# Narrow attentions: score banks apart from a ring of single banks for maxima, weighted sums in one block

## What was changed

Scores get four banks of their own, one pair for lanes 0 and 1 and one for lanes 2 and 3; a score pair waits for the exponential that read the same pair a step before. Banks 4 to 6 become a ring of single banks that the maxima of each lane and all feeds take in turn, and bank 7 holds the weighted sum. Each lane's maxima have a matmul, a signal and a reduction of their own, in the lane order 2, 3, 0, 1. Both halves of a weighted sum are issued behind the maxima of the slot. VectorE takes a feed ahead of the maxima of its slot, no longer between them.

```diff
+LANE_ORDER = (2, 3, 0, 1)
...
-    RING, PRING, CTXB, XB = 3, 3, 6, 7
-    ring, xs = [], []
+    RING, RINGB, PRING, CTXB = 3, 4, 3, 7
+    ring = []
     for m_now, s_now, x_now in slots:
-        first, rest = s_now[0:1], s_now[1:]
-        ring += [("s", 2 * n) for n in first] + [("m", 2 * m) for m in m_now]
-        ring += [("s", 2 * n + 1) for n in first] + [("m", 2 * m + 1) for m in m_now]
-        ring += [("s", 2 * n + p) for n in rest for p in range(2)]
+        ring += [("m", n, l) for n in m_now for l in LANE_ORDER]
         if x_now is not None:
-            xs.append(x_now)
-    number = {entry: e for e, entry in enumerate(ring)}
-    x_number = {entry: e for e, entry in enumerate(xs)}
+            ring.append(x_now)
+    number = {name: e for e, name in enumerate(ring)}
...
-        def pair(entry):
-            e = number[entry] % RING
-            return ps[:, 2 * e:2 * e + 2, :]
+        def pair(n, p):
+            return ps[:, 2 * p:2 * p + 2, :]
+
+        def bank(name):
+            return ps[:, RINGB + number[name] % RING, :]
...
 
                     e = number[name]
                     if e >= RING:
-                        who, n = ring[e - RING]
-                        out = exped if who == "s" else max_out
-                        pe.wait_ge(out.sem, out.base + n + 1)
-                    return pair(name)
+                        before = ring[e - RING]
+                        took = took_a if by_act(before) else took_v
+                        pe.wait_ge(took.sem, took.base + taken_like(before))
+                    return bank(name)
 
                 def score(n, p):
 
                     u, j, c, t, q0, m = s_piece(n)
-                    out, b = entry(("s", 2 * n + p)), j % 2
+                    out, b = pair(n, p), j % 2
+                    if n >= 1:
+                        pe.wait_ge(exped.sem, exped.base + 2 * n + p - 1)
...
-                def maxima(n, x):
+                def maxima(n, l):
 
                     u, j, c, tile, kc, m = m_piece(n)
-                    out, b, p = entry(("m", 2 * n + x)), j % 2, 1 - x
-                    if x == 0 and (n == 0 or m_steps[n - 1][0] != u):
-                        named = [y for y in xs if y[0] == "build" and y[2] == j and (y[3] <= c if y[1] == "k" else y[3] == c)]
+                    out, b = entry(("m", n, l)), j % 2
+                    if l == LANE_ORDER[0] and (n == 0 or m_steps[n - 1][0] != u):
+                        named = [y for y in ring if y[0] == "build" and y[2] == j and (y[3] <= c if y[1] == "k" else y[3] == c)]
                         pe.wait_ge(built.sem, built.base + 2 * max(nth(y) for y in named))
                     source = main if kind == "a" else pure
                     masked = kc == c
-                    for i, l in enumerate((2 * p, 2 * p + 1)):
-                        mm = nc.tensor.matmul(out[:, i, 0:m], source["q"][rows(l), b, tile * P:(tile + 1) * P],
-                                              source["k"][rows(l), b, kc * BANK:kc * BANK + m], start=True,
-                                              stop=not masked, tile_position=(LANE * l, 0))
-                    if masked:
-                        for i in range(2):
-                            mm = nc.tensor.matmul(out[:, i, m - P:m], w["identb"][:, :], w["mask_qk"][:, :], start=False,
-                                                  stop=True)
-                    mm.then_inc(max_in.sem, 1)
+                    mm = nc.tensor.matmul(out[:, 0:m], source["q"][rows(l), b, tile * P:(tile + 1) * P],
+                                          source["k"][rows(l), b, kc * BANK:kc * BANK + m], start=True,
+                                          stop=not masked, tile_position=(LANE * l, 0))
+                    if not masked:
+                        mm.then_inc(given.sem, 1)
+
+                def mask_maxima(n, l):
+
+                    u, j, c, tile, kc, m = m_piece(n)
+                    if kc == c:
+                        nc.tensor.matmul(bank(("m", n, l))[:, m - P:m], w["identb"][:, :], w["mask_qk"][:, :],
+                                         start=False, stop=True).then_inc(given.sem, 1)
+
+                def two_maxima(n, lanes):
+
+                    for l in lanes:
+                        maxima(n, l)
+                    for l in lanes:
+                        mask_maxima(n, l)
...
                 def feed(name):
 
-                    e = x_number[name]
-                    if e >= 1:
-                        took = took_a if by_act(xs[e - 1]) else took_v
-                        pe.wait_ge(took.sem, took.base + taken_like(xs[e - 1]))
+                    out = entry(name)
                     if name[0] == "tanh":
                         side, c = name[1:]
-                        mm = nc.tensor.matmul(ps[:, XB, :], wq if side == "q" else wk, XN[:, chunk(c)], start=True, stop=True)
+                        mm = nc.tensor.matmul(out, wq if side == "q" else wk, XN[:, chunk(c)], start=True, stop=True)
...
-                    mm.then_inc(x_in.sem, 1)
+                    mm.then_inc(given.sem, 1)
...
                     for n in s_now[0:1]:
                         score(n, 0)
                     for n in m_now:
-                        maxima(n, 0)
-                    for n in behind[0:1]:
-                        apply(n, 0)
+                        two_maxima(n, LANE_ORDER[0:2])
                     for n in s_now[0:1]:
                         score(n, 1)
                     for n in m_now:
-                        maxima(n, 1)
+                        two_maxima(n, LANE_ORDER[2:4])
                     for n in behind[0:1]:
+                        apply(n, 0)
                         apply(n, 1)
                     for n in behind[1:]:
                         apply(n, 0)
...
-                    nc.scalar.activation(pr[:, n % PRING, p, :, 0:m], pair(("s", 2 * n + p))[:, :, 0:m], ACT.Exp,
+                    nc.scalar.activation(pr[:, n % PRING, p, :, 0:m], pair(n, p)[:, :, 0:m], ACT.Exp,
...
-                def reduce_pair(n, x):
+                def take_maxima(n, lanes):
 
                     u, j, c, tile, kc, m = m_piece(n)
-                    p = 1 - x
-                    dve.wait_ge(max_in.sem, max_in.base + 2 * n + x + 1)
-                    nc.vector.tensor_reduce(pmax[:, u % 2, 2 * p:2 * p + 2, tile - CH * c, kc], pair(("m", 2 * n + x))[:, :, 0:m],
-                                            AX.X, ALU.max).then_inc(max_out.sem, 1)
+                    for l in lanes:
+                        dve.wait_ge(given.sem, given.base + number["m", n, l] + 1)
+                        nc.vector.tensor_reduce(pmax[:, u % 2, l, tile - CH * c, kc:kc + 1], bank(("m", n, l))[:, 0:m],
+                                                AX.X, ALU.max).then_inc(took_v.sem, 1)
 
                 def join_maxima(u):
 
                     c = units[u][1]
...
                 for s, (m_now, s_now, x_now) in enumerate(slots):
-                    for n in m_now:
-                        reduce_pair(n, 0)
                     if s and slots[s - 1][2] is not None and not by_act(slots[s - 1][2]):
                         take(slots[s - 1][2])
                     for n in m_now:
-                        reduce_pair(n, 1)
+                        take_maxima(n, LANE_ORDER)
                         if n == last_m[m_steps[n][0]]:
                             join_maxima(m_steps[n][0])
```

More of the change, by code:

```diff
@@ L451, in narrow_attention @@
         wq, wk, wv = (w["a_in"][:, E * n:E * (n + 1)] for n in range(3))
-        taken, m_row = slice(0, 3), 3 * D
+        copies, m_row = slice(0, 3), 3 * D
     else:
         wq, wk, wv = w["b_q"][:, :], w["b_k"][:, :], w["b_v"][:, :]
-        taken, m_row = slice(0, 4, 2), 2 * D
+        copies, m_row = slice(0, 4, 2), 2 * D
     wo = w[f"{kind}_out"]
@@ L462, in pattern @@
         return w["n_pat"][:, n:n + 1]
-    RING, PRING, CTXB, XB = 3, 3, 6, 7
-    ring, xs = [], []
+    RING, RINGB, PRING, CTXB = 3, 4, 3, 7
+    ring = []
     for m_now, s_now, x_now in slots:
-        first, rest = s_now[0:1], s_now[1:]
-        ring += [("s", 2 * n) for n in first] + [("m", 2 * m) for m in m_now]
-        ring += [("s", 2 * n + 1) for n in first] + [("m", 2 * m + 1) for m in m_now]
-        ring += [("s", 2 * n + p) for n in rest for p in range(2)]
+        ring += [("m", n, l) for n in m_now for l in LANE_ORDER]
         if x_now is not None:
-            xs.append(x_now)
-    number = {entry: e for e, entry in enumerate(ring)}
-    x_number = {entry: e for e, entry in enumerate(xs)}
+            ring.append(x_now)
+    number = {name: e for e, name in enumerate(ring)}
     def by_act(name):
         return name[0] in ("v", "tanh", "build")
+    taken, of_kind = {True: 0, False: 0}, {}
+    taken_count, kind_count = {}, {}
+    for name in ring:
+        taken[by_act(name)] += 1
+        of_kind[name[0]] = of_kind.get(name[0], 0) + 1
```

(66 more changed lines are left out.)

4 lines of the change are left out of this document (2 added, 2 removed).

## The computation

```python
q, k, v = jnp.split(x @ in_proj_w.T + in_proj_b, 3, axis=-1)   # 16 heads of 8
scores = jnp.einsum('bqhd,bkhd->bhqk', q, k) * d ** (-0.5)
scores = jnp.where(_mask(s)[None, None], -jnp.inf, scores)     # mask: j > i
attn = jax.nn.softmax(scores, axis=-1)
ctx = jnp.einsum('bhqk,bkhd->bqhd', attn, v).reshape(b, s, e)
return ctx @ out_proj_w.T + out_proj_b
# the second one adds to the scores, before the mask:
QJ = jnp.einsum('bhid,hde->bhie', jnp.tanh(Q), J_attn)
scores = scores + lambda_attn * jnp.einsum('bhie,bhje->bhij', QJ, jnp.tanh(K))
```

## Baseline

| | |
|---|---|
| median of 3 runs | 3665.86 us (3655.5 to 3668.29) |
| profiled execution: its own time, its span | 3671.32 us, 3669.5 us |
| granted TensorE clock, mean | 0.834 |
| busy in the whole span | PE 3306.1, DVE 2376.1, ACT 2072.2, POOL 1479.9 us |
| busy in 400 to 600 us (first narrow attention) | PE 174.80, DVE 135.32, ACT 121.78, POOL 49.78 us |
| busy in 1000 to 1200 us (second narrow attention) | PE 192.63, DVE 117.12, ACT 117.80, POOL 40.44 us |
| maxima reductions of the two, first and last start | 54.7 and 1340.1 us |
| exponentials of the two, first and last start | 77.1 and 1395.5 us |

### Profiler output for the unedited kernel

One profiled execution on the slowest core, in us unless ns is written; L12 is line 12 of the kernel. 1 busy time (PEld: TensorE's weight loads), 2 busy tenths in 40 slices (PEclk: granted clock), 3 DMA queues, 4 the chain that ended last, 5 costly groups with the idle time before them and its releaser, 6 DMA issues. The chain is left out here.

```text
span 3669.5 us, 47026 instructions
## 1 busy us (share of the span) xinstructions
PE 3306.1 (90%) x18432; PEld 1142.6 (31%) x18432; DVE 2376.1 (65%) x2983; ACT 2072.2 (56%) x2719; POOL 1479.9 (40%) x1018
## 2 busy tenths in 40 slices
PE   6889989878999899688888876999999999999997
PEld 3323323423333234111111143333333333333324
DVE  3676573236555742799999965766666667666635
ACT  2556556324665563699999932555555555545553
POOL 3544510022112000000000001888888888888891
PEclk7889788878999888555555576999999999999998
DMA  2000000000000000212111001000000001000000
GB/s 95 24 24 24 13 1 1 0 1 1 1 1 1 1 1 1 54 13 20 13 19 14 7 1 28 17 15 15 15 15 15 15 15 29 15 15 15 15 1 12
DMA packets 52510, 53.64 MB, mean 15 GB/s; under 512 B 41473, under 2 KB 42625, under 8 KB 51778
## 3 DMA queue, kind: packets, MB, share of 16 engines
q1 hardware_dynamic: 49698, 41.18, 5.9%
q0 software_dynamic: 2592, 9.44, 0.8%
HBM read 25.44 MB, written 4.19 MB: 8 GB/s over the span
## 5 line engine op out<-in xcount | busy, mean ns | idle before, releaser
L1736 POOL TENSOR_TENSOR wi_acc<-wi_acc,wi_pr 128x1024 f32<-128x1024 f32 x448 | 1053.3, 2351 | 148.5 <-ACT wi_pr L1930 100.7
L829 DVE TENSOR_REDUCE na_pmax<-ps 128x2 f32<-128x1024 f32 (+3 forms) x640 | 672.0, 1063 | 451.1 <-PE ps L658 229.1
L1930 ACT ACTIVATE wi_pr<-ps,d_undo 128x1024 f32<-128x1024 f32 x512 | 561.9, 1112 | 591.1 <-PE ps L1766 557.4
L1985 DVE TENSOR_REDUCE wi_pmax<-ps 128x1 f32<-128x512 f32 x1024 | 659.0, 686 | 352.5 <-PE ps L1808 351.8
L787 ACT ACTIVATE na_pr<-ps,n_undo 128x1024 f32<-128x1024 f32 (+3 forms) x640 | 617.4, 985 | 397.5 <-PE ps L639 229.8
L1194 PE MATMUL ps<-di_qs,di_ks 72*128 72x512 bf16 x1024 | 528.9, 621 | 84.4 <-ACT ps L1222 28.2
L1205 DVE TENSOR_REDUCE di_m_head<-ps 128x1 f32<-128x1024 f32 x512 | 580.7, 1224 | 13.9 <-PE ps L1194 13.9
L1222 ACT ACTIVATE ps<-ps,di_m_head 128x1024 f32<-128x1024 f32 x512 | 557.1, 1091 | 21.6 <-DVE di_m_head L1205 21.6
L1780 PE MATMUL ps<-wi_pr,wi_v 128*64 128x512 f32 x2048 | 494.4, 603 | 1.2 <-ACT wi_pr L1930 1.2
L683 PE MATMUL ps<-na_pr,na_vs 128*32 128x256 f32 (+1 forms) x4608 | 379.6, 416 | 10.7 <-ACT na_us L779 10.0
L1763 PE MATMUL ps<-wi_qq,wi_kk 128*128 128x512 f16 x1024 | 309.9, 384 | 6.6 <-ACT wi_pr L1930 5.7
(11 more groups left out here) (342 smaller groups left out, 3489.2 us busy)
## 6 DMA issues: line engine op xcount, KB each, us to landing
wi_qq<-wi_high SPq DMA_DIRECT2D x32, 256.0 KB, 4.3
bf_tu<-f_up POOLq DMA_DIRECT2D x9, 512.0 KB, 4.8
bf_td<-f_down POOLq DMA_DIRECT2D x9, 512.0 KB, 5.6
di_qs<-dq_parts SPq DMA_DIRECT2D x144, 32.0 KB
di_ks<-dk_parts SPq DMA_DIRECT2D x144, 32.0 KB
wi_kh<-wi_high SPq DMA_DIRECT2D x16, 256.0 KB, 3.1
wi_kk<-wi_high SPq DMA_DIRECT2D x16, 256.0 KB, 4.8
wi_kk<-wi_low SPq DMA_DIRECT2D x16, 256.0 KB, 4.7
```

Source lines behind the costliest of these rows:

```text
L829: nc.vector.tensor_reduce(pmax[:, u % 2, 2 * p:2 * p + 2, tile - CH * c, kc], pair(("m", 2 * n + x))[:, :, 0:m], AX.X, ALU.max).then_inc(m ...
L1736: nc.gpsimd.tensor_tensor(part, so_far, pr[:, n % RING, :], ALU.add).then_inc(summed.sem, 2 if t == 1 else 1)
L1930: nc.scalar.activation(pr[:, n % RING, :], ps[:, slot(n):slot(n) + 2, :].rearrange("p a b -> p (a b)"), ACT.Exp, scale=w["d_undo"][:, inde ...
L1985: nc.vector.tensor_reduce(pmax[:, 2 * j + n:2 * j + n + 1], bank(e + n), AX.X, ALU.max).then_inc(took_v.sem, 1)
```

## A guess before measuring

No engine was taken as full in the narrow attentions; TensorE, issuing in order, came nearest. Terms -75 - 20 + 65 = -30 us gave 3636 us, 8 times in 10 within 3560 to 3715.

## Timing with the edit

The changed kernel takes 3693.35 us (median of 5 runs, 3686.91 to 3716.12) beside 3665.96 us for the kernel before (5 runs), 27 us slower by the medians. The profiled execution took 3693.35 us, with a span of 3691.6 us.

What follows compares the result with a forecast made beforehand.

Steps and rivals of the forecast that it cites:

- The weighted sums in one block: Narrow attentions, TensorE: joining two halves of a weighted sum saves at most 54 us over 256 joins; counted as -20 us.
- Exponentials no longer holding the banks of the maxima: Narrow attentions: TensorE's 148 us of waits at the maxima for ScalarE go; half counted as gained, -75 us.
- Splitting 640 reductions into 1280: Maxima reductions on VectorE: each split adds 0.15 us, +96 us of VectorE, partly hidden; counted as +65 us.
- That the wide slots were bound by VectorE: In full-width steps of the narrow attentions, VectorE was taken to be already continuous; part of the +65 us count.
- That dependence: In the ring of three single banks, lane 1 waits for lane 2 of its own step; within the +65 us.
- These last two together: Narrow attentions: the exponentials' waits removed, -75 us, and the split reductions, +65 us; together a gain of 10 us.
- The strongest way to the other side: Full-width steps: VectorE's 96 us show almost whole, the ring stalls TensorE; about 3712 us; slower by over 0.5%: chance 0.34.

## Looking back

### Why the prediction was wrong

The main cause of the loss is that the weighted sums were joined and moved behind the maxima of their slot. With all else as in the change, putting their first half back between the two maxima pairs took the kernel from 3693 to 3659 us, against 3663 to 3666 us before. TensorE issues in order, and the second maxima pair of a slot needs a bank that is still being read, by VectorE's reduction in the new ring and by the exponential in the old one; half a weighted sum, 0.57 us of work that was ready, ran in that wait. Behind the maxima it waits with them: idle time before the maxima for VectorE, weight loads and matmuls added, was 231 us in the change and 131 us with the half put back. Of the 34 us the place is half: with the whole sum between the maxima pairs, in one block, the kernel took 3676 us. The other 17 us came from dividing it, and why stays open.

Step by step, the forecast of 3636 us, which was 57 us too low:

- The weighted sums in one block were counted as a gain of 20 us. This is the step that failed. The block is cheaper by itself (16 matmuls start to next start in 1.01 us, two halves of 0.57 us in 1.14), but only its length was priced, not what the first half had been hiding. On the new ring the order cost 34 us where 20 were to be gained, 54 of the 57 us. On the old ring, with nothing else changed, it cost 112 us (3663 to 3775).
- Exponentials no longer holding the banks of the maxima: 148 us of such waits were read as TensorE's, half of them counted as gained, 75 us. But 115 of the 148 are idle time before weight loads, which overlaps matmuls, and only 33 before matmuls. The maxima did lose these waits, while the scores' waits for the exponential of the step before rose from 27 to 128 us, so by the same count 48 us went instead of 75.
- Splitting 640 reductions into 1280 was priced at 96 us of VectorE's time, 65 of it showing. It was 31 us: two of 0.686 us, the duration of one reduction, were set against 1.23 us, where queued ones overlap and start 0.60 us apart (128x512) and 1.13 us apart (128x1024), 0.07 us for a split instead of 0.15. That the wide slots were bound by VectorE was read from one row of three reductions; before all 448 reductions of that width VectorE idled 274 us. The cost came in as waits for VectorE, which rose from 52 to 231 us before the maxima, because a ring of three gives the bank of lane 2 to lane 1 of the same slot. The forecast named that dependence, and did not join it to the removal of the work that covered it.
- These last two together were to give 10 us. With the half sum put back, the rest of the change gave 4 us, which is not clear of the noise (ratio 0.9981, interval 0.996 to 1.0002). As a sum this part of the forecast was near, by luck, as no term of it held. A term was missing too: the two lanes of a maxima pair no longer ran at the same time, and some maxima matmul was running during 358 us there against 243 before.
- The strongest way to the other side, 3712 us, had the ring of three stall TensorE as long as the exponentials did, and the 96 us of VectorE show almost whole. The first is near what happened (148 us of waits went, 179 came); the 96 us were 31, and it still booked the 20 us of the sums as won.

That the lanes of a maxima pair run one after the other is not the cause of the 27 us: with the half sum put back they still did (358 us of activity; 393 in the change), and the loss was gone. With the two matmuls of a pair held until both their banks were free, they overlapped again (264 us) and the kernel took 3704 us, no faster, but it also waited longer: TensorE ran no matmul in 185 us of the maxima stretches, against 95 in the change. That the time follows VectorE's pace was shown in the change by reducing only half the columns: 3560 us.

The granted clock moved too. In the maxima stretches it was 0.77 and 0.84, means of the levels 1.2 and 2.4 GHz over 2.4, where the kernel before had 0.82 and 0.89. Length times clock comes to 449 + 523 us against 449 + 525, the same. So against the kernel before, the loss can be read as a lower clock just as well, and a single execution doesn't separate the two. The runs without the order do: with the half sum put back the span's clock was 0.818 to 0.831 over ten runs and 0.819 to 0.829 in the change, 0.825 on average in both, and yet the loss was gone. Over the whole span, length times clock is 3060 us for the kernel before, 3053 for the change and 3018 with the half put back. By this rough measure, which takes all the time as going with the clock, the order costs 35 us, and the new ring had gained 42, of which the lower clock left 4 in the time. What stays open is why the new ring runs at a lower clock than the old one, 0.832 to 0.838 over 13 runs. Lanes one after the other do not explain all of it: the old ring with the sums behind the maxima kept its lanes together (248 us of activity) and ran at 0.820.

### What to carry to other kernels

On an engine that issues in order, work that is ready was worth most here in front of a wait; before joining blocks to save their switching, find the wait that each block covers, and price the move by that. When the number of buffers in a ring is smaller than the pieces of a step, a step waits for itself: look which piece takes the bank of which, and put the independent work between those two. For the cost of splitting an instruction take the rate of a row of successive ones, not the duration of one.

### What the runs showed of the hardware

- Splitting a queued reduction costs 0.07 us. A row of the kernel before with six in a row, and one of the changed kernel with eight:

```profile
902.40 6.88 DVE L829 TENSOR_REDUCE na_pmax<-ps 128x2 f32<-128x1024 f32 x6
149.96 4.88 DVE L843 TENSOR_REDUCE na_pmax<-ps 128x1 f32<-128x512 f32 x8 [0.28 <-PE ps L665]
```

Less the last one, of 1.22 and 0.68 us, they start 1.13 and 0.60 us apart, so a split adds 2 x 0.60 - 1.13 = 0.07 us. The Trainium skill, "Vector Engine (DVE) Microarchitecture Reference", section "5.2 Measured stream behaviour on trn2", states about 75 ns of fixed cost for each instruction after the overlap of the queue; the trace agrees.
- Four matmuls of 32 rows each, two of scores and two of maxima, started together at 527.08 us in the changed kernel and took 0.39 us by their modelled ends, as long as one (0.38 at 525.76). The Trainium skill, "TensorE: Matmul & The Clock Gate", section "Part 3: Packing small matmuls — row/col tiling", says that matmuls on different row groups run at the same time; the trace agrees. A wait between two of them takes that away: the maxima of lanes 0 and 1 started 0.74 us apart.
- The same score matmul took 0.61 us at a granted clock of 0.50 (1.2 GHz) and 0.39 us at 1.00 (2.4 GHz), in the changed kernel:

```profile
461.60:462.20 0.60, 0.60 (x7) 0.14 (x6) 0.00 (x0) 0.46 (x1) 0.00 (x0) 0.50 0.00 0
527.10:528.60 1.50, 1.15 (x12) 0.32 (x8) 1.46 (x3) 1.09 (x2) 0.00 (x0) 1.00 0.00 0
...
461.63 0.61 PE L647 MATMUL ps<-na_main_q,na_main_k 32*128 32x512 f16 x2
```

So a lower clock by itself makes TensorE look busier, and busy time does not tell what lowered it. In the first maxima stretch it was busy 484 of 547.5 us at 0.82 in the kernel before, 535 of 583 us at 0.77 in the change, and 496 of 592.8 us at 0.77 with both banks of a pair awaited first.
